# An adaLN transformer block in fp32 on eight cores: fp32r products of split halves against plain fp32 products with four heads in four row groups

## What was changed

The kernel is rewritten without halves: every product is one plain fp32 matmul on the operands as they come, and all splitting goes. q and k are laid out in four tiles of 128 rows, four heads in each, every head in a slot of 32 rows of which it uses 17 (16 channels and one row for the maximum; the weights' other columns are zero). A matmul of the scores therefore sits in one of four row groups, and the first pass of two heads and the second pass of two others, a tile apart, are issued in turn over the four groups. Four heads' maxima are transposed together and VectorE adds the result to all 128 rows of q. The gates' two products become one of 512 columns, the stacking matmuls and DMAs go, the second half's modulation is computed ahead of the maxima, the bias of v is added after the attention, and input and output are laid out by partition on the host.

```diff
+HT = 4
+HBLK = 32
+TILES = H // HT
+ROWS = D + 1
+VW = 32
...
+SECOND = tuple(HT * n + u for n in range(TILES) for u in (2, 3, 0, 1))
+RING = (*range(0, 12), "tok0", 12, 13, 14, 15, "tok1", "tok2", "tok3")
...
-            def three(out_ap, a_hi, a_lo, b_hi, b_lo, first, last):
-                pe.matmul(out_ap, a_hi, b_hi, start=first, stop=False)
-                pe.matmul(out_ap, a_hi, b_lo, start=False, stop=False)
-                return pe.matmul(out_ap, a_lo, b_hi, start=False, stop=last)
...
+            def qk_tile(tile):
+                for which in range(2):
+                    for k in range(KC):
+                        last = pe.matmul(qk_bank(tile, which), wqk[:, tile, k, which, :], h1[:, k, :], start=(k == 0), stop=(k == KC - 1))
+                    if tile == 0 or which == 1:
+                        last.then_inc(t_qk, 1)
+            def tile_ready(tile):
+                if tile == 0:
+                    pe.wait_ge(v_qk, 1)
+                    pe.wait_ge(a_qk, 1)
+                else:
+                    pe.wait_ge(a_qk, 2 * tile + 1)
...
+            def s1(h, t):
+                last = pe.matmul(halves(ring(h))[:, t, :], head(h, 0)[:, P * t:P * (t + 1)], head(h, 1), start=True, stop=True)
+                if t == NT - 1:
+                    last.then_inc(t_s1, 1)
+            def s2(h, t):
+                last = pe.matmul(halves(second_bank(h))[:, t, :], head(h, 1)[:, P * t:P * (t + 1)], head(h, 0), start=True, stop=True)
+                if t == NT - 1:
+                    last.then_inc(t_s2, 1)
+            def scores(first, second):
+                if second:
+                    pe.wait_ge(v_q2, second[0] // HT + 1)
+                    for h in second:
+                        n = SECOND.index(h)
+                        if n < 2:
+                            tile_ready(n + 1)
+                        elif n >= len(B_S2):
+                            pe.wait_ge(a_exp, n - len(B_S2) + 1)
+                if first:
+                    tile_ready(first[0] // HT)
+                    for h in first:
+                        ring_free(h)
+                for t in range(NT):
+                    for h in second:
+                        s2(h, t)
+                    for h in first:
+                        s1(h, t)
+            def max_T(n):
+                pe.wait_ge(v_ring, PLACE[HT * n + HT - 1] + 1)
+                if n == 0:
+                    pe.wait_ge(a_v, 1)
+                else:
+                    pe.wait_ge(v_q2, n)
+                for t in range(NT):
+                    last = pe.transpose(ps[:, B_M, P * t:P * (t + 1)], neg_max[:, n % 2, t, :], ident)
                 last.then_inc(t_m, 1)
...
+            pe.wait_ge(s_wqk[0], DX)
+            pe.wait_ge(a_h1, 1)
+            pe.wait_ge(v_h1, 1)
+            qk_tile(0)
+            qk_tile(1)
+            scores((0, 1), ())
+            pe.wait_ge(s_wv, DX)
+            for t in range(NT):
+                for k in range(KC):
+                    last = pe.matmul(halves(B_V)[:, t, :], h1[:, k, P * t:P * (t + 1)], wv[:, k, :], start=(k == 0), stop=(k == KC - 1))
+            last.then_inc(t_v, 1)
+            scores((2, 3), ())
+            pe.wait_ge(s_wqk[1], DX)
+            qk_tile(2)
+            pe.wait_ge(p_negmax, 1)
+            max_T(0)
+            qk_tile(3)
+            scores((4, 5), (2, 3))
+            scores((6, 7), (0, 1))
+            pe.wait_ge(s_wgate, DX)
+            tile_ready(3)
             for k in range(KC):
+                last = pe.matmul(ps[:, B_GATE, :], silu_wide[:, k, :], wgate[:, k, :], start=(k == 0), stop=(k == KC - 1))
+            last.then_inc(t_gates, 1)
+            max_T(1)
+            scores((8, 9), (6, 7))
+            p_v(0)
+            scores((10, 11), (4, 5))
+            o_tokens(0)
+            max_T(2)
+            scores((12, 13), (10, 11))
+            p_v(1)
+            scores((14, 15), (8, 9))
+            o_tokens(1)
+            max_T(3)
+            p_v(2)
+            scores((), (14, 15))
+            o_tokens(2)
+            scores((), (12, 13))
+            p_v(3, (2, 3))
+            o_channels(0)
+            residual()
+            p_v(3, (0, 1))
+            proj(0)
+            o_tokens(3)
+            o_channels(1)
+            proj(1)
+            keep_warm(WARM_NORM, B_WARM2)
...
+                    last = pe.matmul(ps[:, B_F1[f % len(B_F1)], 0:T], w1[:, k, P * f:P * (f + 1)], h2[:, k, :],
+                                     start=(k == 0), stop=(k == KC - 1))
...
+                    last = pe.matmul(ps[:, B_F2[t], 0:C], gelu[:, f, P * t:P * (t + 1)], w2[:, f, :], start=(f == 0), stop=(f == FT - 1))
...
+            def qk_out(tile, which):
+                c = BQ + 2 * tile + which
+                act.activation(qk[:, tile, which, :], qk_bank(tile, which), ACT.Identity, bias=col[:, c:c + 1]).then_inc(a_qk, 1)
...
+            act.wait_ge(t_qk, 5)
+            qk_out(3, 0)
+            qk_out(3, 1)
+            exp(2, 3, 0, 1)
+            act.wait_ge(t_gates, 1)
+            act.activation(gates_raw[:, :, :].rearrange("p a n -> p (a n)"), ps[:, B_GATE, :], ACT.Copy).then_inc(a_gates, 1)
+            exp(6, 7)
+            o_out(0)
+            exp(4, 5, 10, 11)
+            o_out(1)
+            exp(8, 9)
+            o_out(2)
+            exp(14, 15, 12, 13)
+            act.wait_ge(t_oT, 1)
+            act.activation(oT[:, 0, :], ps[:, B_OT[0], 0:T], ACT.Identity, bias=col[:, BV:BV + 1]).then_inc(a_oT, 1)
+            o_out(3)
...
+            def max_into_q(n):
+                dve.wait_ge(t_m, n + 1)
+                if n:
+                    dve.wait_ge(a_qk, 2 * n + 1)
+                else:
+                    dve.wait_ge(v_qk, 1)
+                dve.tensor_tensor(qk[:, n, 0, :], ps[:, B_M, 0:T], qk[:, n, 0, :], ALU.add).then_inc(v_q2, 1)
...
+            adaln(wada2, SHIFT2, range(0, 2 * KC))
+            dve.wait_ge(p_negmax, 1)
+            maximum(0, 1, 2, 3)
+            max_into_q(0)
+            maximum(4, 5, 6, 7)
+            max_into_q(1)
+            maximum(8, 9, 10, 11)
+            max_into_q(2)
+            maximum(12, 13, 14, 15)
+            max_into_q(3)
+            dve.wait_ge(t_oT, 2)
+            dve.tensor_scalar(oT[:, 1, :], ps[:, B_OT[1], 0:T], col[:, BV + 1:BV + 2], None, ALU.add).then_inc(v_oT, 1)
+            statistics(lambda t: ps[:, B_X2[t], 0:C], lambda t: dve.wait_ge(t_proj, t + 1), stats2, mv2, ve2, v_bn2, v_mv2, v_ve2)
...
-                pool.tensor_tensor(wqk_lo[:, n, :, :], wqk_raw[:, n, :, :], wqk_hi[:, n, :, :].bitcast(F32), ALU.subtract).then_inc(p_wqk, 1)
-            pool.tensor_tensor(wp_lo[:, :, :], wp_raw[:, :, :], wp_hi[:, :, :].bitcast(F32), ALU.subtract).then_inc(p_wplo, 1)
-                pool.tensor_tensor(w2_lo[:, ff, :], w2_raw[:, ff, :], w2_hi[:, ff, :].bitcast(F32), ALU.subtract).then_inc(p_w2lo, 1)
-                dve.tensor_tensor(g_lo[:, f, :], gelu[:, f, :], g_hi[:, f, :].bitcast(F32), ALU.subtract).then_inc(v_glo, 1)
...
+    w_tiles = np.zeros((P, TILES, KC, 2, P), np.float32)
+    b_rows = np.zeros((P, TILES, 2), np.float32)
+    for h in range(H):
+        tile, j = divmod(h, HT)
+        r = HBLK * j
+        for which in range(2):
+            w_tiles[:, tile, :, which, r:r + D] = k_tiles(w_qkv[:, C * which + D * h:C * which + D * (h + 1)])
+            b_rows[r:r + D, tile, which] = b_qkv[C * which + D * h:C * which + D * (h + 1)]
+        b_rows[r + D, tile, 1] = 1.0
```

More of the change, by code:

```diff
@@ L25, with adaln_block @@
 FT = F // P
[L26 to L36, removed]
 EPS = 1e-6
 SCALE = float(D) ** -0.5
-WARM_INPUTS, WARM_NORM = 12, 7
 DX = 16
-COND, BADA, BQ, BK, B1, ONE_K = 0, KC, 5 * KC, 6 * KC, 7 * KC, 7 * KC + FT
-NCOLS = ONE_K + 1
-SHIFT1, SCALE1, SHIFT2, SCALE2 = 0, KC, 2 * KC, 3 * KC
-R_GATES, R_PROJ, R_B2, R_V = 0, 2 * C, 3 * C, 4 * C
-Q_HI, Q_LO, K_HI, K_LO = range(4)
-def adaln_block(nc, x, cols, rows, ident_in, sel_in, wada1_in, wada2_in, wgate_in, wqk_in, wv_in, wp_in, w1_in, w2_in, out):
+HT = 4
[3 more added lines that the diff above has]
+VW = 32
+COND, BADA, B1, BV, BQ, IDENT = 0, 2, 10, 18, 20, 28
+COND_ROW = IDENT + P
+NCOLS = COND_ROW + C
+SHIFT1, SCALE1, SHIFT2, SCALE2 = 0, KC, 2 * KC, 3 * KC
+R_GATES, R_BIAS = 0, 2 * C
+NROWS = 4 * C
+WARM_FIRST, WARM_H1, WARM_NORM = 14, 3, 7
+SECOND = tuple(HT * n + u for n in range(TILES) for u in (2, 3, 0, 1))
+RING = (*range(0, 12), "tok0", 12, 13, 14, 15, "tok1", "tok2", "tok3")
+PLACE = {item: n for n, item in enumerate(RING)}
+def adaln_block(nc, x, cols, rows, wada1_in, wada2_in, wgate_in, wqk_in, wv_in, wp_in, w1_in, w2_in, out):
     ctx = ExitStack()
@@ L124, in adaln_block @@
[L124 to L127, removed]
+        wgate = sb("wgate", [P, KC, 2 * C])
+        wqk = sb("wqk", [P, TILES, KC, 2, P])
+        wv = sb("wv", [P, KC, C])
+        wp = sb("wp", [P, KC, C])
+        w1 = sb("w1", [P, KC, F])
+        w2 = sb("w2", [P, FT, C])
+        warm_in = sb("warm_in", [P, 512], BF16)
```

(194 more changed lines are left out.)

686 lines of the change are left out of this document (107 added, 579 removed).

## What the kernel has to compute

```python
mod = silu(c) @ w_ada + b_ada          # shift, scale and gate for attention and for the MLP
h = layernorm(x) * (1 + scale_msa) + shift_msa
q, k, v = split(h @ w_qkv + b_qkv)     # 16 heads, d = 16, 256 tokens
attn = softmax(q @ k.T * d ** -0.5)    # per head, 256 x 256
x = x + (attn @ v @ w_proj + b_proj) * gate_msa
h = layernorm(x) * (1 + scale_mlp) + shift_mlp
x = x + (gelu(h @ w1 + b1) @ w2 + b2) * gate_mlp
```

## Baseline

| what | value |
|---|---|
| median of three timed runs | 80.94 us (79.59 to 81.05) |
| span of the profiled execution, slowest core | 79.2 us |
| spans of the eight cores | 75.0 to 79.2 us |
| TensorE matmul busy | 62.3 us, 79% of the span, 363 instructions |
| VectorE busy | 48.0 us, 61% |
| GpSimd busy | 37.3 us, 47% |
| ScalarE busy | 31.1 us, 39% |
| 30 to 40 us: TensorE busy, granted clock | 10.00 of 10.00 us, 0.53 |
| 40 to 50 us | 7.05 of 10.00 us, 0.98 |
| 63 to 75 us | 9.72 of 12.00 us, 0.86 |

### Profiler output for the unedited kernel

How to read it: one execution, slowest core, us unless ns; L and a number is a source line. 1 busy time by engine, 2 the same in 40 slices (tenths; PEclk the granted TensorE clock), 3 DMA queues, 4 the chain that set the end, 5 groups by cost and what they waited for, 6 DMA issues and landing times.

```text
span 79.2 us, 1075 instructions; the slowest of 8 cores (75.0 to 79.2 us)
## 1 busy us (share of the span) xinstructions
PE 62.3 (79%) x363; PEld 46.2 (58%) x363; DVE 48.0 (61%) x102; ACT 31.1 (39%) x66; POOL 37.3 (47%) x34
## 2 busy tenths in 40 slices
PE   2992159999999799999999970099966709999960
PEld 1331048997787487673655440089724509999950
DVE  2069872147496666259946799973486992954220
ACT  4320434067267747285097709001006107950000
POOL 4938050999209994099300599500089970000000
PEclk9999655599965555555599999555799998589999
DMA  1997899951999999000000000000000000000011
GB/s 8 239 268 118 235 400 329 202 225 34 153 110 128 238 397 389 17 4 0 0 0 0 0 12 0 0 0 0 0 0 0 0 0 0 8 0 0 30 36 66
DMA packets 3477, 7.22 MB, mean 91 GB/s; under 512 B 384, under 2 KB 1792, under 8 KB 3216
## 3 DMA queue, kind: packets, MB, share of 16 engines
q1 hardware_dynamic: 3296, 6.95, 34.6%
q10 hardware_dynamic: 144, 0.14, 1.2%
q0 software_dynamic: 32, 0.07, 0.2%
HBM read 6.11 MB, written 0.26 MB: 80 GB/s over the span
## 4 chain that ended last, share of the span: by engine, by line
PE 53%; DMA 18%; DVE 13%; SPq 6%; issue 5%; ACT 1%; POOL 1%; DVEq 0%
DMA wgate<-wgate_dram 10%; DMA k_stack<-k_lo 8%; PE ps L310 6%; PE ps L320 5%; PE ps L274 5%; PE ps L291 4%; PE ps L362 4%; PE ps L243 4%; PE ps L241 4%; PE ps L242 4%; SPq L218 4%; DVE w_hi L732 3%; DVE wada L677 3%; PE ps L503 2%; DVE h_lo L694 2%
## 5 line engine op out<-in xcount | busy, mean ns | idle before, releaser
L709 DVE TENSOR_REDUCE neg_max<-ps 128x2 f32<-128x512 f32 x16 | 10.5, 689 | 6.5 <-PE ps L274 6.4
L611 ACT ACTIVATE probs<-ps 128x512 f32<-128x512 f32 x16 | 8.8, 596 | 7.3 <-PE ps L310 7.2
L274 PE MATMUL ps<-k_stack,q_stack 64*128 64x256 f32 (+1 forms) x32 | 8.4, 430 | 0.5 <-DMA k_stack<-k_lo 0.5
L377 PE MATMUL ps<-result 128*128 128x512 bf16 x19 | 6.3, 496 | 1.5 <-DVE result L753 1.5
L310 PE MATMUL ps<-q_stack,k_stack 64*128 64x256 f32 (+1 forms) x32 | 7.4, 381 | 0.0
L274 PEld LDWEIGHTS ps<-k_stack,q_stack 64*128 64x128 f32 (+1 forms) x32 | 6.0, 282 | 2.4 <-issue 1.3
L310 PEld LDWEIGHTS ps<-q_stack,k_stack 64*128 64x128 f32 (+1 forms) x32 | 5.8, 262 | 1.4 <-issue 1.0
L868 POOL TENSOR_TENSOR rstd<-ve,minus_half 128x1 f32<-128x1 f32 x4 | 2.2, 556 | 8.4 <-DVE ve L742 8.4
L926 POOL TENSOR_TENSOR w_raw<-w_raw,gates 128x1024 f32<-128x1024 f32 x2 | 4.7, 2355 | 3.0 <-DMA w_raw<-w_dram 3.0
L320 PE MATMUL ps<-probs,v_ext 128*32 128x256 f32 x64 | 5.6, 450 | 0.6 <-DVE o_raw L713 0.6
L677 DVE CUSTOM_DVE_ANT_0 wada<-wada,silu_row,col 128x256 f32<-128x256 f32 x8 | 5.8, 742 | 0.0
(11 more groups left out here) (132 smaller groups left out, 158.8 us busy)
## 6 DMA issues: line engine op xcount, KB each, us to landing
w_raw<-w_dram SPq DMA_DIRECT2D x2, 1024.0 KB, 9.4
row<-rows_dram SPq DMA_DIRECT2D x1, 640.0 KB, 8.5
wada<-wada_dram SPq DMA_DIRECT2D x2, 256.0 KB, 4.6
wqk_raw<-wqk_dram SPq DMA_DIRECT2D x2, 256.0 KB, 7.6
wgate<-wgate_dram SPq DMA_DIRECT2D x2, 256.0 KB, 8.2
wada<-wada_dram SPq DMA_DIRECT2D x1, 512.0 KB, 9.6
x_in<-x_dram SPq DMA_DIRECT2D x1, 256.0 KB, 3.8
sel_raw<-sel_dram SPq DMA_DIRECT2D x1, 256.0 KB, 8.6
```

What stands on the lines that cost most here:

```text
L274: last = pe.matmul(halves(B_S1[h % len(B_S1)])[:, t, :], stacked(q_stack, q_stack2, h)[:, P * t:P * (t + 1)], stacked(k_stack, k_stack2, h ...
L377: pe.matmul(ps[:, bank, :], warm_in[:, 0:P], warm_in[:, 0:512], start=True, stop=True)
L611: act.activation(probs[:, p % 4, u, :, :], halves(B_S2[h % len(B_S2)]), ACT.Exp, scale=SCALE).then_inc(a_exp, 1)
L709: dve.tensor_reduce(place, halves(B_S1[h % len(B_S1)]), AX.X, ALU.max, negate=True).then_inc(v_max, 1)
```

## Measured

The edit cost 5.0% of the run time.

The kernel after takes 84.14 us (median of four runs, 83.21 to 84.80) against 81.0 us for the kernel before on the same chip: 1.050 times as long, 95% interval 1.037 to 1.062. It is slower, where faster was forecast.

The account below looks back on a forecast made before the run. TensorE, and in one hole VectorE, was taken to bound the kernel where the change acts. From 80.9 us, 9.6 and 2.5 added and 4, 4, 3, 5, 4 removed gave 73.0; 2.5 for low clock made 75.5 us, range 70.5 to 82.5.

Parts of the forecast that it names:

- the allowance for the low clock: Whole kernel: 2.5 us added for some stretches at the lower clock, where a product costs 0.97 us.
- The full-clock sum: Whole kernel: 80.9 + 9.6 - 4 - 4 - 3 - 5 - 4 + 2.5 = 73.0 us, before the low-clock addition.
- the strongest way to the other side: Scores and q/k products at the lower clock throughout, or row groups not side by side: 8 us more, 84 us; slower 0.17.
- These waits: Attention: six calls of scores wait for a maximum of 0.69 us each, giving back 2 to 3 us.
- An fp32 product: Products of 256 columns in q, k, F1 and F2: 0.50 us each where three fp32r matmuls were 0.36.
- F1 and F2: 16 products each become 16.0 us instead of 11.5.
- splitting and idle time: Ahead of F1 and of q and k: splitting and the idle time behind it go, about 4 us saved.
- q and k were put at 8.0 us: q and k, slots half empty: 16 fp32 products, 8.0 us, instead of 24 fp32r matmuls, 2.9 us.
- ten calls of scores over four row groups: Scores in the attention: 10 four-group calls take 11 us against about 15 at the lower clock.
- A call over four: Scores: one four-group call takes about 1.1 us if the groups run side by side.
- The hole in which TensorE waited for VectorE's splitting: From 45.89 to 51.17 us VectorE finishes modulation and splits weights while TensorE waits; removing it saves about 5 us.
- 4 us of stacking and DMAs: The stacking and its DMAs are removed, saving about 4 us.

## Looking back

### Why the prediction was wrong

The forecast was 75.5 us, 70.5 to 82.5 us, against 81 us before; 84.14 us was measured, 3.1 us slower than the 81.0 us before instead of 5.4 us faster.

**The main cause is TensorE's clock in the second half of the attention.** In the trace after the change the granted clock is 0.50, 1.2 GHz, from 38.80 to 55.20 us on the slowest core, with TensorE busy 15.35 us of those 16.40, and all eight cores have such a stretch there, of 16 to 20 us. Filling TensorE's waits ahead of it with 32 small bf16 matmuls on zeros, which only adds work, took the stretch away on all cores of the traced execution and brought the kernel from 84.14 to 78.36 us. Those 5.8 us (5.1 to 6.2 by the other ways of comparing) are more than the whole loss of 3.1 us. A second, independent sight of it: with maxima taken over half of the keys, the clock stayed up through most of the attention on five cores and fell on three in one and the same execution, and the spans were 72.3 to 73.5 us on the five and 77.5 to 80.0 us on the three. The unchanged kernel after shows it too: in one of its four executions one core took 72.7 us at a mean clock of 0.977, and the seven others 80.5 to 83.0 us at 0.83 to 0.85.

**The step that failed is the allowance for the low clock.** The prediction's sum, with the new work at the full clock, came to 73.0 us, and it added 2.5 us for "some stretches" at the lower level, without saying which stretches or why so little. The long stretch alone cost about 5.8 us, and a core that hardly saw the low clock was 10.3 us shorter than the slowest one beside it (72.7 against 83.0 us); with maxima over half of the keys the same comparison gave 10.0 us (70.8 against 80.8 us, clocks 0.976 and 0.841). The full-clock sum itself came near: that core's 72.7 us, with the 1.8 us by which the times lie above the slowest span, make 74.5 us. Part of that nearness is luck, because terms of the sum were wrong in both directions, as told below. The prediction had named scores and products of q and k at the low clock throughout, 84 us, as the strongest way to the other side; that is what came in kind, though for the second half of the attention alone, so that the 84 is met in part by chance. What the profile of the kernel before offered as a warning was that the clock there is low from about 22 to 40 us while TensorE is busy without a gap: being busy was not enough then either. The Trainium skill, "TensorE: Matmul & The Clock Gate", Part 1, says that the low level is the default and that activity releases it. The trace agrees on the two levels, but in the long stretch TensorE was busy for 15.35 of 16.40 us and the clock stayed at the low one.

**What came just before the fall.** The rewrite ties the second pass of four heads to one chain: the last maximum of the tile (0.69 us), the transpose, VectorE's addition to q (0.42 us), the next call. TensorE waits 1.12 us for the maxima and 0.52 us for the addition just ahead of the fall. These waits were foreseen, 2 to 3 us in all; they measured 3.9 us on the slowest core. With fillers in them the same calls ran at the full clock up to the last microsecond of the second pass on all cores of the traced execution; short low stretches came from there on. Whether the end of idleness or the wider matmuls of the fillers (128 rows instead of 17) held the clock was not told apart. The waits do not bring the fall every time either: with maxima over half of the keys a core with waits of 0.52, 0.61, 0.52 and 0.61 us kept its clock, and so did, by its mean of 0.977, one core of the unchanged kernel in one execution. What decides it on a given core stays open.

**The low clock is not new.** The kernel before also has a low stretch in its attention, from about 22 to 40 us on its slowest core, and its mean clock was lower (0.83 on the mean of the cores, against 0.87 after). What it costs the kernel before was not measured by an experiment; from 30 to 40 us TensorE is busy without a gap, so there are no waits that could be filled. The cores of its traced execution hint at less than in the kernel after: the two with the shortest low stretches in the attention (mean clock 0.864) took 75.0 and 75.3 us, the three with the lowest mean clocks (0.774 to 0.785) 76.1 to 79.2 us. So the statement is about the kernel after: with the long stretch gone it takes 0.973 of the time before (0.943 to 1.003), with the clock as it falls 1.050 (1.037 to 1.062).

**The terms of the sum.** An fp32 product was put at 0.50 us and took 0.44 us, which over the 48 products of q, k, F1 and F2 makes the sum 2.9 us too high. F1 and F2 were put at 4.5 us more for their products, against about 4 us for splitting and idle time that go there and ahead of q and k; from the start of F1 to the end of F2 the stage took 14.1 us instead of 14.7, on the mean of the cores. q and k were put at 8.0 us and took 8.9 us on the slowest core (5.26 us for the first two tiles, which fell into a short low stretch, 1.92 and 1.73 for the others); at the full clock the first two tiles took 3.7 us on another core. The prediction counted ten calls of scores over four row groups, but only six have four; the other four have two and take as long, so that the sum does not suffer. A call over four was put at 1.1 us and took 1.08 us for 16 records at the full clock, where a call over two groups took 1.06 us for 8: the groups do run side by side. The Trainium skill, "TensorE: Matmul & The Clock Gate", Part 3, says that matmuls in different row groups run at the same time, and the trace agrees. At the low clock the call over four takes 2.02 us.

**What was put too high.** The hole in which TensorE waited for VectorE's splitting was put at 5 us. From the end of the second pass to the end of the projection the kernel before takes 10.4 us on the mean of the cores, the kernel after 9.5 us, and 8.4 us with the waits filled, so the gain is 0.9 to 2.0 us. The hole was not all idle. On the slowest core of the kernel before TensorE worked in it on products with v and transposes:

```profile
46.04 1.07 PE L320 MATMUL ps<-probs,v_ext 128*32 128x256 f32 x16 [0.64 <-DVE o_raw L713]
...
47.31 0.38 PE L335 MATMUL ps<-ident,o_raw 128*128 128x128 f32 x2
51.56 0.69 PE L335 MATMUL ps<-ident,o_raw 128*128 128x128 f32 x2 [3.87 <-DVE o_raw L713]
```

It was idle for 0.64 and 3.87 us. The kernel after does that work too, and has two new waits there, of 0.62 and 0.58 us, for VectorE's part in the same stage. And the scores do begin 3.5 us earlier, for which 4 us of stacking and DMAs had been put, but 1.5 of the 3.5 us come from the earlier first q/k product, and half of the q and k products, 3.7 us, had only moved behind that point, into the first pass, with 1.9 us for v and 2.0 to 3.3 us for the gates. From the start to the end of the first pass the kernel after takes 25.3 us instead of 16.3, on the mean of the cores.

**What the q and k products are worth.** With half of them left out (8 products, 3.5 us) and nothing else changed, the kernel took 84.29 us, 1.029 of the kernel before instead of 1.050; with the waits filled the same cut was worth 1.9 us, 78.36 to 76.5 us, and 3.1 us on the mean span of the cores (74.5 to 71.4 us). The added fp32 work is thus part of the loss, but the smaller one.

### What to carry to other kernels

Read the granted clock over the stage that a change rebuilds before summing durations, and price that stage at both levels: here 1.08 or 2.02 us a call. Where a change puts waits of half a microsecond or of one into a TensorE-bound stage, look at the clock behind them; matmuls on zeros in such waits are a cheap way to find out what the clock costs there, and here they gave 5.8 us. They do not show by themselves that the waits were the reason. When cores of one execution differ in span, compare their clocks first: the same program shows then about what the clock costs, here 72.7 against 83.0 us.

### What the runs showed of the hardware

The clock did not come back while TensorE was busy with this work: once low, it stayed at 0.50 for 16.4 us on core 7, with TensorE busy for 15.35 of them, mostly on matmuls of 17 rows or of 32 columns and some 128x128 transposes. It rose there during the residual's matmuls on all 128 rows and columns, which run from 54.51 to 56.23 us (0.50 in the window 54.0 to 55.2, 0.64 in 55.2 to 56.2). With the waits filled, the same narrow matmuls ran at the full clock throughout on core 7, mean clock 0.983, and with maxima over half of the keys they did so up to the end of the second pass on core 2, without any fillers. So the narrow matmuls and these waits do not by themselves always bring the fall. The same program on eight cores of one execution can differ in it: 0.977 on one core and 0.83 to 0.85 on seven.

At the full clock an fp32 product of 128 rows, 128 columns and 256 moving columns took 0.44 us in a dense stream, where three fp32r matmuls took 0.36 us. Eight fp32 products of 17 rows in four row groups took 1.08 us, and four in two row groups 1.06 us.
